# Reloading a layer's weights on TensorE's signals, two of them ahead of the store of the rows

### What is the reference?

```python
for l in range(L):                       # L = 4
    q, k, v = heads(h @ Wq[l] + bq[l]), heads(h @ Wk[l] + bk[l]), heads(h @ Wv[l] + bv[l])
    a = band_attention(q, k, v, mask)    # each token sees +-64 positions
    a = a.transpose(0, 2, 1, 3).reshape(B, S, Hd)
    h = layer_norm(h + a @ Wo[l] + bo[l], ln1_s[l], ln1_b[l])
    f = jax.nn.gelu(h @ W1[l] + b1[l], approximate=False)   # 192 -> 768
    h = layer_norm(h + f @ W2[l] + b2[l], ln2_s[l], ln2_b[l])
```

### What does the change do?

The wait before the next query and key weights is for `qk_ps`, which TensorE raises after its last projection matmul, instead of `qk`, which ScalarE raises after copying the result; that before the value weights is for `v_ps` instead of `v`. `w1` and `w2` of the next layer are issued in the last half before its store, each behind the signal of the last up or down matmul that reads it. `vec2` and `b1` stay behind the store.

```diff
--- before.py
+++ after.py
@@ -1457,9 +1457,15 @@
                     sp.dma_start(wo[:], a["wo"][bass.ds(l, 1)].rearrange("o p c n -> (o p) c n")).then_inc(w_back, 16)
                     sp.dma_start(vec[:], a["vec"][bass.ds(l, 1), 4 * D:7 * D].to_broadcast([P, 3 * D])).then_inc(w_back, 16)
 
+                def load_ffn_part(l, dst, key):
+                    sp.dma_start(dst[:], a[key][bass.ds(l, 1)].rearrange("o p c n -> (o p) c n")).then_inc(w_ffn, 16)
+
                 def load_ffn(l):
-                    for dst, key in ((w1, "w1"), (w2, "w2")):
-                        sp.dma_start(dst[:], a[key][bass.ds(l, 1)].rearrange("o p c n -> (o p) c n")).then_inc(w_ffn, 16)
+                    load_ffn_part(l, w1, "w1")
+                    load_ffn_part(l, w2, "w2")
+                    load_ffn_rows(l)
+
+                def load_ffn_rows(l):
                     sp.dma_start(vec2[:], a["vec"][bass.ds(l, 1), 7 * D:9 * D].to_broadcast([P, 2 * D])).then_inc(w_ffn, 16)
                     sp.dma_start(b1[:], a["b1"][bass.ds(l, 1)].rearrange("o p n -> (o p) n")).then_inc(w_ffn, 16)
 
@@ -1496,16 +1502,22 @@
                     new = lambda s, it, pair: None if last else turn(s, it, pair, l + 1)
 
                     def next_qk():
-                        tok.wait_apart(sp, "qk", 1, it + 1, None, c_in, 48)
+                        tok.wait_apart(sp, "qk_ps", 1, it + 1, None, c_in, 48)
                         load_qk(l + 1)
 
                     def next_v():
-                        tok.wait_apart(sp, "v", 1, it + 1, None, c_in, 48)
+                        tok.wait_apart(sp, "v_ps", 1, it + 1, None, c_in, 48)
                         load_v(l + 1)
 
                     def next_back():
                         tok.wait_apart(sp, "hb2", 1, it + 1, None, c_in, 48)
                         load_back(l + 1)
+
+                    def next_ffn():
+                        tok.wait_apart(sp, "w1_ps", 1, it + 1, None, c_in, 48)
+                        load_ffn_part(l + 1, w1, "w1")
+                        tok.wait_apart(sp, "w2_ps", 1, it + 1, None, c_in, 48)
+                        load_ffn_part(l + 1, w2, "w2")
                     if embeds:
                         with sp.Fori(0, PAIRS - 2 - EMBED_AHEAD) as i:
                             two(i, None, True, True)
@@ -1521,8 +1533,8 @@
                     half(new(0, it + 3, 1), new(1, it + 2, 0), new(0, it + 2, 0), turn(1, it + 1, n + 1, l),
                          turn(0, it + 1, n + 1, l), next_back)
                     half(new(1, it + 3, 1), new(0, it + 3, 1), new(1, it + 2, 0), new(0, it + 2, 0),
-                         turn(1, it + 1, n + 1, l))
-                    load_ffn(l + 1)
+                         turn(1, it + 1, n + 1, l), next_ffn)
+                    load_ffn_rows(l + 1)
 
                 load_qk(0)
                 constants_in()
```

### What did one profiled run look like?

One profiled execution on the slowest core, in us unless ns is written; L12 is line 12 of the kernel. 1 busy time (PEld: TensorE's weight loads), 2 busy tenths in 40 slices (PEclk: granted clock), 3 DMA queues, 4 the chain that ended last, 5 costly groups with the idle time before them and its releaser, 6 DMA issues. The chain is left out here.

```text
span 5015.7 us, 115949 instructions
## 1 busy us (share of the span) xinstructions
PE 4695.9 (94%) x39756; PEld 3620.2 (72%) x39756; DVE 3697.9 (74%) x8998; ACT 2657.5 (53%) x5788; POOL 1163.1 (23%) x1094
## 2 busy tenths in 40 slices
PE   5999999999999999999999999789999946999998
PEld 4777777788887788887788888567777733666656
DVE  7888987788888788887788888588888854343432
ACT  2666666666666666666666666355555511111111
POOL 2333321112121111212121122100000002454543
PEclk8999999999999999999999999899999967999999
DMA  6555555455445545444545544344444411333332
GB/s 135 114 114 113 113 113 107 107 106 105 99 97 104 113 101 106 102 99 101 115 97 105 105 100 99 80 95 103 102 101 101 102 54 26 90 71 91 70 92 46
DMA packets 1258912, 488.49 MB, mean 97 GB/s; under 512 B 1062350, under 2 KB 1245446, under 8 KB 1258790
## 3 DMA queue, kind: packets, MB, share of 16 engines
q1 hardware_dynamic: 1231046, 450.02, 40.9%
q0 software_dynamic: 27744, 36.92, 4.3%
HBM read 162.41 MB, written 60.28 MB: 44 GB/s over the span
## 5 line engine op out<-in xcount | busy, mean ns | idle before, releaser
L689 ACT ACTIVATE pT<-banks 128x384 f32<-128x384 f32 x1920 | 861.7, 499 | 293.3 <-PE banks L472 286.7
L917 DVE TENSOR_REDUCE mx<-banks 128x4 f32<-128x768 f32 x768 | 718.9, 949 | 192.9 <-PE banks L439 192.8
L1175 POOL TENSOR_TENSOR rstd<-ve,half 128x2 f32<-128x2 f32 x288 | 216.0, 750 | 2496.1 <-DVE ve L823 2496.1
L392 PE MATMUL banks<-maskb,eyeb 128*128 128x384 bf16 (+1 forms) x2048 | 638.5, 312 | 51.0 <-DVE mx L921 18.3
L439 PE MATMUL banks<-qkT 128*128 128x192 bf16 (+2 forms) x3840 | 634.7, 248 | 0.0
L472 PE MATMUL banks<-qkT 128*128 128x192 bf16 (+2 forms) x3840 | 616.8, 247 | 0.6 <-ACT banks L692 0.5
L556 PE MATMUL banks<-w,pT 128*128 128x192 f32 x3072 | 554.5, 330 | 0.0
L556 PEld LDWEIGHTS banks<-w,pT 128*128 128x128 f32 x3072 | 492.7, 190 | 42.4 <-issue 21.9
L542 PE MATMUL banks<-nT,w 128*128 128x256 f32 x1920 | 475.3, 383 | 17.7 <-DMA b<-in_b 8.1
L370 PE MATMUL banks<-wqk,hTa 97*128 97x384 f32 (+1 forms) x1280 | 451.5, 495 | 29.7 <-ACT hTa L696 23.2
L750 ACT ACTIVATE pT<-banks,b 128x256 f32<-128x256 f32 x768 | 294.4, 482 | 329.6 <-PE banks L545 329.6
(11 more groups left out here) (243 smaller groups left out, 9108.7 us busy)
## 6 DMA issues: line engine op xcount, KB each, us to landing
hcur<-hbuf SPq DMA_DIRECT2D x160, 192.0 KB, 2.5
resid<-hbuf SPq DMA_DIRECT2D x160, 192.0 KB, 2.5
amb<-am_d SPq DMA_DIRECT2D x130, 192.0 KB, 3.0
hbuf<-hout SPq DMA_DIRECT2D x128, 192.0 KB, 2.0
exp_wg<-in_ewg SPq DMA_DIRECT2D x16, 768.0 KB, 4.2
exp_wu<-in_ewu SPq DMA_DIRECT2D x16, 768.0 KB, 5.7
exp_wd<-in_ewd SPq DMA_DIRECT2D x16, 576.0 KB, 7.1
xs<-xr SPq DMA_DIRECT2D x32, 272.0 KB, 2.2
```

The costliest lines, as they stand in the source:

```text
L392: nc.tensor.matmul(part(dst), eyeb[:], part(mask), start=True, stop=ph is not tok)
L689: ph.inc(nc.scalar.activation(pT[s][:, h % NPT, :], keys_bank(ph, s, h)[:, 0:SCOLS], ACT.Exp, scale=SCALE), "p", s)
L917: last = nc.vector.tensor_reduce(mx[s][:, :, at].rearrange("p t h -> p h t"), src[:, :, 0:SCOLS].rearrange("p h (t k) -> p h t k", t=T), A ...
```

### How long did it take before?

| | before |
|---|---|
| median of 3 runs | 5028.47 us |
| the profiled execution's own time | 5017.46 us |
| its span | 5015.7 us |
| mean granted clock of TensorE | 0.976 |
| TensorE matmuls busy | 4695.9 us (94%) |
| VectorE busy | 3697.9 us (74%) |
| ScalarE busy | 2657.5 us (53%) |
| `w1` and `w2`, per layer | 768 KB and 576 KB, median 4.4 and 5.4 us from issue to landing |
| `vec2` and `b1`, per layer | 192 KB and 3 KB, median 5.4 and 5.6 us |

### What was expected?

Token layers were taken as bound by TensorE; by the chain of transposes and maxima the three changes gain 2.7, 3.9 and 3.0 us, 9.6 in sum, the last change about half a microsecond: 5018.5 us, between 5013 and 5025.

### What happened to the run time?

New time over old: 0.998, so close to no change.

| | before | after |
|---|---|---|
| median of 22 runs each | 5028.20 us (5020.77 to 5037.65) | 5017.47 us (5013.02 to 5025.34) |
| ratio | | 0.998, 95% interval 0.9974 to 0.9986 |
| the profiled execution's own time | 5017.46 us | 5020.87 us |

The kernel is 10.7 us faster by the medians. The two profiled executions stand the other way round: that of before was quicker than any of its 22 timed runs, that of after slower than its median. So the ends of the two traces can't be compared, and what follows compares intervals from one instruction to another inside each trace.

A forecast was written before the change was run, and what follows sets the result against it.

The forecast's parts named there:

- A wait that ends on TensorE goes into the time.: Token layers: TensorE runs one half after another with hardly a gap, so its waits, 8.1 us for `b1`, count in full.
- the wait for `b1`: First up matmul at the three changes between token layers: TensorE's 8.1 us in all was expected to go.
- The chain as the limit: Transposes, then row maxima, queued behind the loads: gains 2.7, 3.9 and 3.0 us at the three changes, 9.6 in sum.
- The new wait at the scores: At each layer change the chain gains less than TensorE, so a new wait of 0.5 to 1 us should appear.
- The clock: Gaps at the layer changes also cost granted clock, 0.93 over the second: 2 to 3 us more over two of three.
- The earlier signals for the query and value weights: Those loads are held by their place in the queue: no gain, and the 6.5 us wait for `wqk` stays.
- The change into the causal phase: The last layer change, from token layers into the causal phase, was to add about half a microsecond of gain.
- The other side: Early weights run beside the previous half's transposed maxima and masks; scores start 4 to 5 us late per change, 5032 us.

### Why was the prediction right, and where a step of it missed?

**The time.** I forecast 5018.5 us, between 5013 and 5025; it is 5017.47 us, against 5028.20 before. At a layer change the up and down weights (1.3 MB) had been loaded behind the store of the finished rows. Two things stood behind that load: TensorE's first up matmul, which waited 8.1 us in all at three changes, and, on SyncE's in-order stream, the transposes of the stacks and of the row maxima and the copy of the maxima, without which TensorE can't start its next scores. The main cause of the gain is that the weights left the way of both: the next scores start 17.00, 17.90 and 16.65 us after the store in place of 18.84, 20.72 and 19.34, 7.35 us less in sum. With only this part of the diff the kernel took 5015.17 us, against 5025.13 for the kernel before timed beside it. That the total came within about 1 us of the forecast is in part luck: two terms of the sum were too large, as told below, and the traces account for less than was measured.

**"A wait that ends on TensorE goes into the time."** This step failed, though the wait for `b1` did vanish as forecast. With the same transfers at their old place but into spare buffers, so that TensorE waited for none of them, the kernel took 5026.96 us (ratio 1.0008, 0.9999 to 1.0017): no gain. What the runs show in its place is that the scores are held by the chain on SyncE's stream: TensorE came to the scores early and stood there 4.51, 4.02 and 4.60 us for the maxima. Before the change the same could be seen at the first layer change, though not at the other two, where TensorE did not stop at the scores: the wait of 2.07 us for `b1` was followed, in the same half, by one at the scores:

```profile
915.81 0.71 SPq L1239 DMA_DIRECT2D qkT<-mrT  x1
...
918.11 0.23 PE L396 MATMUL banks<-mseq,eyeb 128*128 128x128 bf16 x1 [1.12 <-DMA qkT<-mrT]
```

A second wait right behind the first is a sign that the first may go at little or no gain.

**The chain as the limit, one by one.** The prediction did take the sum from this chain, and here it was right in mechanism, some 2 us off in size: forecast 2.7, 3.9 and 3.0 us for the three changes, 9.6 in sum; measured from the store on 1.84, 2.82 and 2.69, 7.35 in sum. The loads issued between the store and the transposes fell from four to two, which brought the transposes 0.96, 1.15 and 1.17 us nearer to the store; and without the weights in flight they took 8.52, 9.13 and 8.40 us against 9.59, 10.16 and 9.35, about 1 us less each, where I had reckoned with 1 to 2. The new wait at the scores is 1.62, 1.34 and 1.41 us where I had said 0.5 to 1. The Trainium skill, DMA: Bandwidth & Descriptors, "Queues, rings and completion order", has it that on each DMA engine the descriptors of a queue are taken in the order of its ring. By that a small load behind a large one lands late, and the trace agrees: `b1` is 3 KB and took 5.2 to 6.8 us from issue to landing behind the weights at the three changes, and 3.4 to 3.9 us with the weights gone ahead. The trace does not tell the order in the queue from the mere load on the DMA engines.

**The clock.** I gave it 2 to 3 us over two of the changes. In the 28 us behind the store the granted clock was 1.00, 0.94 and 0.94 before and 1.00 at all three after. So the direction holds; how much of the time it is was not measured alone. It is no term beside the chain but inside it: at the second change before, the half clock lay between the stop for `b1` and the scores (the eight matmuls of the output projection, begun at 1688.36, took 2.77 us, against 1.46 at full clock), and so in the 20.72 us.

**The earlier signals for the query and value weights.** Forecast to do nothing. With these alone the kernel took 5024.94 us against 5025.13, ratio 1.0 (0.9991 to 1.0009), and the wait for `wqk` stayed (6.5 us before, 7.3 with the signals alone, 7.1 after).

**The change into the causal phase.** This step failed too, at a small size. Forecast half a microsecond; it brought none. From the last store to the first transpose on TensorE it is 7.32 us before (3208.03 to 3215.35) and 7.33 after (3210.39 to 3217.72).

**The other side.** I named early weights that would collide with the maxima and masks of the previous half and hold up the scores by 4 to 5 us at each change, 5032 us in all. At the first change after, the weights are issued right behind the copy of the maxima, and the scores come 4.91 us behind that copy against 4.18 before; but in the kernel without any reload it is 4.36 us with almost the same stop before them (1.72 us against 1.85 after). So what the early traffic can have cost there is half a microsecond, not 4 or 5. It did cost something a few microseconds further on, which I named nowhere. From the first score of that half to the store of the rows it was 8.94, 9.02 and 9.01 us before, and 8.94 to 9.08 in the other three kernels without early loads; it was 10.62, 10.06 and 9.00 after, and 9.50, 10.30 and 9.00 with only the feed-forward weights early. At the second change that is a new stop of TensorE, 1.40 us long, amid the attention matmuls (0.90 and 1.64 us at the first two changes with only the feed-forward weights early). At the first change after, it is 3.4 us of half clock, in which a matmul takes 0.52 us in place of 0.33:

```profile
890.97 0.23 PE L396 MATMUL banks<-mseq,eyeb 128*128 128x128 bf16 x1 [1.85 <-issue]
...
892.49 0.52 PE L392 MATMUL banks<-mseq,eyeb 128*128 128x384 bf16 x1
...
895.87 0.33 PE L392 MATMUL banks<-mseq,eyeb 128*128 128x384 bf16 x1
```

Together this takes back 2.7 us of the 7.35 in this trace. The stop is there in both kernels with early loads and in none of the other four, so it is a price of the early loads; the half clock stands in one of the two alone, and may be chance. Why TensorE stops is not shown. The packet records of queue q8, which the profile calls "instruction", point at late program code: at these two changes its next 16 KB start 0.0 to 0.8 us after the first score in the four kernels without early loads, and 2.9 to 3.5 us after it in the two with them.

**What stays open.** From the store on the stretches account for 7.35 of 10.7 us, and with what was lost ahead of the store for 4.6. The interval of the ratio begins at 7.0 us, and one trace of each kernel is uncertain by some 2 us in such a sum, so noise may cover the rest; half-clock stretches at other places come and go from one execution to the next, and one profile of each kernel can't tell. Nor was the fourth case tried, the chain shortened with TensorE's wait kept.

### What carries over to other kernels?

When a wait is to be removed, look for what the same engine waits for next in that stage and how late it would come with the first wait gone; if both hang on the same in-order queue, price the queue and not the wait. A cheap test is to keep the transfers and let nothing wait for them. Large loads that no one needs soon belong where the issuing queue has nothing urgent behind them, here behind the last matmul that reads the old weights, and the store and the small rows can follow.

### What did the runs show of the hardware that was not expected?

The granted clock tells the two placements apart. In the 28 us from the store, it was below 1.00 at eight of nine layer changes in the three kernels that load the weights behind the store (before, the signals alone, the spare buffers), and 1.00 at all nine in the three that do not. Ahead of the store the new placement is not free of it: the stretch of 3.4 us at half clock 10 us before the first store after the change falls outside these windows. The kernel with the spare buffers, where TensorE stood 4.51, 4.02 and 4.60 us in one piece:

```profile
898.00:926.00 28.00, 23.49 (x189) 19.14 (x188) 17.54 (x46) 15.06 (x34) 4.15 (x5) 0.94 0.64 145
1683.00:1711.00 28.00, 23.89 (x186) 19.02 (x185) 17.30 (x45) 14.91 (x33) 4.22 (x5) 0.94 0.61 145
2465.00:2493.00 28.00, 23.40 (x172) 18.75 (x173) 16.35 (x43) 13.61 (x30) 3.05 (x4) 0.88 0.65 144
```

The kernel without reload, whose longest stop there was 1.01 us:

```profile
1677.00:1705.00 28.00, 26.82 (x258) 21.07 (x257) 21.98 (x52) 16.71 (x37) 4.84 (x5) 1.00 0.49 94
2455.00:2483.00 28.00, 27.64 (x261) 22.37 (x261) 22.83 (x53) 17.28 (x38) 4.79 (x5) 1.00 0.53 107
```

Before, a stop of 2.07 us was followed by full clock and stops of 3.71 and 2.36 us by a stretch at half clock. A stop of a few microseconds on TensorE can thus cost more than its own length, and some of what its removal brings back stands in the matmuls behind it.
